# Edges sorted by tile: runs of 48 records in batches of 16 columns in place of one scatter per column

## Chip, cores and metric

The kernel runs on one core of a Trainium2 chip. The metric is the device time of one execution in microseconds; a profiled execution gives the trace. Engines: PE (TensorE matmul), PEld (its weight loads), DVE (VectorE), ACT (ScalarE), POOL (GpSimd), SP (SyncE, which here issues DMAs).

## What is computed

Four layers over one graph of N = 12500 nodes with 256 features and E = 200000 edges; the edges are drawn at random and arrive sorted by dst. The part around the change:

```
e_ob  = sigmoid(s_src[src] + s_dst[dst] + att_b)        # 4 heads
ev    = exp(e_ob - max(e_ob))
denom = segment_sum(ev, src);  attn = ev / denom[src]
heads = [segment_sum(attn[:, l:l+1] * h_em[dst], src) for l in range(4)]
...                                                     # dense layers with experts
msgs  = edge_weight[:, None] * feats[dst]
agg   = segment_sum(msgs, src) / segment_sum(edge_weight, src)[:, None]
...                                                     # dense layers, choice of half the nodes
```

Both sums run over the edges of one source node, so the kernel sorts the edges by tile (128 source nodes) once and uses the order twice.

## The kernel before

The program is a row of blocks, each with a barrier at its end: `setup`, `bucket` (the sort), `unpack`, `layer0`, `layer1`, `select`.

`setup` loads the edges as 128 partitions by EJ = 1568 columns, computes for each the tile (src >> 7) and the row, counts the edges of each of the 98 tiles (DVE, one pass over the edges per tile), and gives each tile max(count, 2048) slots; `base_f` holds where they start, `cuts` and `rounds_i` how many units of 512 slots the layers visit. POOL clears a copy of the sorted records (three strided memsets, L275 to L277), which SP writes to DRAM.

`bucket` finds the slot of each edge. Its loop has 98 iterations of 16 columns. Per column DVE makes a one-hot of the tile (L483), PE adds a matmul with `before` to running counts in PSUM (L578), DVE multiplies counts and one-hot and sums to the slot (L498), PE adds the rest of the column (L571). ACT packs records of 3 words (row, weight, dst; L606), and POOL scatters one column per indirect DMA, 128 records of 12 bytes (L468):

```
with pool.Fori(0, EJ // SLOTS) as k:
    ...
        for s in range(h * HALF, (h + 1) * HALF):
            nc.gpsimd.indirect_dma_start(core.sorted, bass.IndirectOffsetOnAxis(ap=slot_at[:, s:s + 1], axis=0),
                                         rec[:, s, :], None).then_inc(scattered[h], 16)
```

The same iteration computes one tile of a node table beside it: DVE normalizes 128 nodes (`node_norm`: L518 to L523, with the 12 steps of L135 to L141, each waiting for the one before), PE transposes (L587), ACT copies (`xnt`, L613), PE multiplies (L591), DVE adds a bias and splits a score into three bf16 parts (`node_row`, L535 to L544); SP stores the row. The order on each engine is the order of the code; semaphores tie the engines together. `Chain.link` is an instruction followed by a wait for it on its own engine.

`unpack` reads the records back, splits them into planes (L754 to L756), turns the row numbers by PE and ACT (L766, L774) and stores three arrays. `layer0` and `layer1` then gather the rows of the dst nodes 128 at a time (POOL, L635) and sum them by one-hot matmuls, unit by unit; a unit that two tiles share is visited for each.

Of the kernel before, what the change touches and what calls it, by code (L numbers as in the profile page):

```python
# [6 lines left out]
I32 = mybir.dt.int32  # L7
# [40 lines left out]
REC = 3  # L48
# [37 lines left out]
class Core:  # L86


    def __init__(self, nc, ctx, io):
# [16 lines left out]
        self.sorted = dram("sorted", [P * CS, REC])  # L106
# [4 lines left out]
    def sorting_constants(self, ctx):  # L111
        self.not_before = self.sb("not_before", [P, P], BF16, ctx)
        self.iota_f = self.sb("iota_f", [P, P], ctx=ctx)
        self.base_f = self.sb("base_f", [P, T + 1], ctx=ctx)
        self.base2_f = self.sb("base2_f", [P, T + 1], ctx=ctx)
# [28 lines left out]
class Edges:  # L144


    def __init__(self, core):
        words = flat(core.rows[:, :, :])
        part = lambda n: words[:, n * EJ:(n + 1) * EJ]
        self.src, self.dst, self.tmp = part(0).bitcast(I32), part(1).bitcast(I32), part(2).bitcast(I32)  # L150
        self.weight, self.row, self.tile, self.junk = part(3), part(4), part(5), part(6)
# [49 lines left out]
def setup(core, w):  # L201
    nc, io = core.nc, core.io
    with ExitStack() as ctx:
# [35 lines left out]
        def _(sp):  # L239
# [4 lines left out]
            sp.wait_ge(cleared, 3)  # L244
            sp.dma_start(core.sorted.rearrange("(p c) r -> p c r", p=P), core.records()).then_inc(sorted_cleared, 16)
# [8 lines left out]
        def _(pool):  # L254
# [4 lines left out]
            for t in (core.before, core.not_before, core.ones_f):  # L259
                nc.gpsimd.memset(t[:], 1.0).then_inc(masks, 1)  # L260
            pool.wait_ge(masks, 5)
            for t in (core.ident_f,):
# [5 lines left out]
            nc.gpsimd.affine_select(out=core.not_before[:, :], in_=core.not_before[:, :], compare_op=ALU.is_ge,  # L268
                                    fill=0.0, base=0, pattern=[[-1, P]], channel_multiplier=1).then_inc(consts_ready, 1)
# [8 lines left out]
            pool.wait_ge(consts_ready, 7)  # L278
            pool.wait_ge(cleared, 3)

        @block.vector
        def _(dve):
# [12 lines left out]
            ch.link(dve.tensor_copy(e.row, e.src))  # L295
# [13 lines left out]
            ch.link(dve.tensor_scalar(nslots[:, :], totals_ps[:, 0:T + 1], float(MIN_SLOTS), None, ALU.max))  # L309
# [13 lines left out]
            ch.link(dve.tensor_scalar(core.base_f[:, T:T + 1], core.base_f[:, T:T + 1], float(LOOK * CHUNKS[0] * P), None, ALU.add))  # L323

            ch.link(dve.tensor_tensor(core.base2_f[:, :], core.base_f[:, :], bcast_ps[:, 0:T + 1], ALU.add))

        @block.tensor
        def _(pe):
            pe.wait_ge(consts_ready, 7)
# [32 lines left out]
            nc.tensor.matmul(totals_ps[:, 0:T + 1], core.ones_f[:, :], hist[:, 1, :], start=False, stop=True)  # L362
            nc.tensor.matmul(bcast_ps[:, 0:T + 1], core.ones_f[:, :], hist[:, 0, :], start=True, stop=True)\
# [28 lines left out]
def bucket(core, w):  # L392

    nc, io = core.nc, core.io
    with ExitStack() as ctx:
        sem = lambda n: core.sem(ctx, n)
        onehot_ready, ranks_psum, rank_read = sem("onehot_ready"), sem("ranks_psum"), sem("rank_read")
        slots_ready, recs_ready = sem("slots_ready"), sem("recs_ready")  # L400
# [3 lines left out]
        col_own, node_own, act_own = sem("col_own"), sem("node_own"), sem("act_own")  # L404
        rest_psum, halves = sem("rest_psum"), sem("halves")

        onehot = core.sb("onehot", [P, 4, T + 1], BF16, ctx)
        rank_junk = core.sb("rank_junk", [P, 4, T + 1], ctx=ctx)
        slot_f = core.sb("slot_f", [P, 2, HALF], ctx=ctx)
        slot_i = core.sb("slot_i", [P, 2, HALF], I32, ctx)  # L410
        slot_p = core.sb("slot_p", [P, 2, HALF], I32, ctx)
        slot_at = core.sb("slot_at", [P, SLOTS], U32, ctx)
        rec = core.sb("rec", [P, SLOTS, REC], ctx=ctx)
# [9 lines left out]
        counts_ps = core.ps(ctx, "counts_ps", [P, 2, 512])  # L423
        xnt_ps = core.ps(ctx, "xnt_ps", [P, 512])
        table_ps = core.ps(ctx, "table_ps", [P, 512])
        e = core.edges
        x_v = io["x"].rearrange("(t p) d -> t p d", p=P)
        tab_v = core.tab0.rearrange("(t p) d -> t p d", p=P)
        block = ctx.enter_context(nc.Block())
        COL_STEPS = 2 * 3  # L430
        NORM_STEPS = 3 + 12 + 1
        NODE_STEPS = NORM_STEPS + 5

        @block.sync
        def _(sp):
# [21 lines left out]
            for h in range(2):  # L457
                sp.wait_ge(scattered[h], 16 * HALF * (EJ // SLOTS))

        @block.gpsimd  # L460
        def _(pool):
            with pool.Fori(0, EJ // SLOTS) as k:
                for h in range(2):
                    pool.wait_ge(recs_ready, 2 * k + (h + 1))
                    pool.wait_ge(slots_ready, 2 * k + (h + 1))
                    pool.sem_inc(halves, 1)
                    for s in range(h * HALF, (h + 1) * HALF):
                        nc.gpsimd.indirect_dma_start(core.sorted, bass.IndirectOffsetOnAxis(ap=slot_at[:, s:s + 1], axis=0),  # L468
                                                     rec[:, s, :], None).then_inc(scattered[h], 16)
# [1444 lines left out]
```

## Time and profile before

| | us |
|---|---|
| median of 3 runs (7201.09 to 7207.41) | 7204.22 |
| profiled execution | 7235.09 |
| its span, first to last instruction | 7233.3 |
| DVE busy | 4156.1 (57%) |
| POOL busy | 4665.3 (64%) |
| PE busy | 4657.8 (64%) |

Busy shares are means over stages with different limits, so the stages have to be read apart. A group of instructions gives its count, busy time, mean duration, and the idle time ahead of it with what ended it.

### The profile page before, as it was taken

How to read it: one execution, taken by the hardware profiler on the slowest of the kernel's cores; microseconds unless marked ns; L12 is line 12 of the kernel's file. 1: busy time of each engine (PE TensorE's matmuls, PEld its weight loads, DVE VectorE, ACT ScalarE, POOL GpSimd, SP SyncE). 2: the span in 40 equal slices, each digit the busy share in tenths (PEclk: the TensorE clock that was granted, in tenths of full speed). 3: DMA queues.
4: the chain of work that ended last, by engine and by line, in shares of the span. 5: the costliest groups of instructions: out<-in, count | busy, mean ns of one | idle time of the engine just before them, and what ended most of it. 6: DMA issues, size and time to landing. Idle time of an engine off the chain costs nothing. (4 is left out here: it accounts for less than half of the span.)

```text
span 7233.3 us, 120274 instructions
## 1 busy us (share of the span) xinstructions
PE 4657.8 (64%) x19638; PEld 3132.5 (43%) x19639; DVE 4156.1 (57%) x16418; ACT 929.9 (13%) x2644; POOL 4665.3 (64%) x4775
## 2 busy tenths in 40 slices
PE   0133333333333488888888888885998999899980
PEld 0022212212212355555555555553666666666650
DVE  7755555555555466666666666663444444444433
ACT  0000000000000022222222222220111111111110
POOL 0277777777777576666666666645777777777730
PEclk9999999999999799998999899887999999999995
DMA  1000000000000322222222222233333333333324
GB/s 50 4 9 9 9 9 9 9 9 9 9 9 8 92 60 57 53 55 55 56 59 52 56 55 56 55 45 100 112 110 110 110 110 112 110 110 110 110 63 139
DMA packets 342474, 427.74 MB, mean 59 GB/s; under 512 B 171390, under 2 KB 251652, under 8 KB 341512
## 3 DMA queue, kind: packets, MB, share of 16 engines
q0 software_dynamic: 177408, 266.04, 15.6%
q1 hardware_dynamic: 111116, 106.07, 4.9%
q10 hardware_dynamic: 53628, 52.77, 2.2%
q14 instruction: 295, 2.42, 0.1%
q8 instruction: 27, 0.44, 0.0%
HBM read 370.37 MB, written 54.15 MB: 59 GB/s over the span
## 5 line engine op out<-in xcount | busy, mean ns | idle before, releaser
L635 POOL DMA_INDIRECT ring<-tab,idx x3184 | 3141.4, 987 | 1350.0 <-issue 920.8
L468 POOL DMA_INDIRECT sorted<-rec,slot_at x1568 | 1506.7, 961 | 838.2 <-issue 526.4
L1150 PE MATMUL agg_ps<-msg,onehot 128*128 x3944 | 1225.6, 453 | 259.0 <-DVE msg L919 129.9
L1452 DVE TENSOR_SCALAR onehot<-niota,nrow,weight 128x128 f32<-128x128 f32 x1972 | 669.1, 362 | 1046.7 <-PE agg_ps L1567 926.0
L1567 PE MATMUL agg_ps<-ring,onehot 128*128 x3944 | 1002.5, 403 | 214.0 <-SPq L1428 158.3
L1150 PEld LDWEIGHTS agg_ps<-msg,onehot 128*128 128x128 f32 x3944 | 797.4, 217 | 531.8 <-issue 423.1
L1567 PEld LDWEIGHTS agg_ps<-ring,onehot 128*128 128x128 f32 x3944 | 755.6, 198 | 456.4 <-issue 352.4
L571 PE MATMUL counts_ps<-onehot,not_before 128*128 128x101 bf16 x1568 | 386.7, 267 | 558.3 <-DVE slot_f L498 558.3
L483 DVE TENSOR_SCALAR onehot<-iota_f,rows 128x101 bf16<-128x101 f32 x1568 | 403.8, 284 | 467.6 <-PE counts_ps L571 371.1
L578 PE MATMUL counts_ps<-onehot,before 128*128 128x101 bf16 x1568 | 384.3, 272 | 294.2 <-DVE onehot L483 294.1
L919 DVE TENSOR_TENSOR msg<-ring,msg (+1 forms) x792 | 512.9, 689 | 79.4 <-ACT msg L1255 46.4
L571 PEld LDWEIGHTS counts_ps<-onehot,not_before 128*128 128x128 bf16 x1568 | 163.5, 104 | 776.5 <-DVE slot_f L498 760.7
L893 DVE TENSOR_TENSOR onehot<-niota,nrow 128x256 f32<-128x256 f32 x986 | 412.5, 425 | 146.1 <-PE agg_ps L1150 117.2
L498 DVE CUSTOM_DVE_ANT_0 rank_junk<-counts_ps,onehot 128x101 f32<-128x101 f32 x1568 | 374.9, 258 | 180.9 <-PE counts_ps L578 177.7
L1575 PE MATMUL bank<-w_dn,h 128*128 128x256 f32 x1600 | 368.8, 384 | 1.6 <-ACT h L1666 1.6
L1575 PE MATMUL bank<-xt,w_up 128*128 128x512 f32 x800 | 365.2, 600 | 1.7 <-ACT xt L1660 1.7
L587 PE MATMUL xnt_ps<-ident_f,xn_node 128*128 128x128 f32 x196 | 67.4, 448 | 438.6 <-DVEq L525 438.6
L1575 PEld LDWEIGHTS bank<-w_dn,h 128*128 128x128 f32 x1600 | 309.1, 194 | 49.5 <-ACT h L1666 3.2
L578 PEld LDWEIGHTS counts_ps<-onehot,before 128*128 128x128 bf16 x1568 | 178.1, 116 | 321.2 <-DVE onehot L483 310.5
L887 DVE TENSOR_SCALAR onehot_t<-chunk_rows,nindex (+1 forms) x397 | 143.3, 361 | 292.4 <-issue 205.9
L1133 PEld LDWEIGHTS score_ps<-s_src,onehot_t 128*128 (+1 forms) x1980 | 132.9, 100 | 379.5 <-issue 310.6
L1133 PE MATMUL score_ps<-s_src,onehot_t 128*128 (+1 forms) x1980 | 171.3, 173 | 190.5 <-DVE onehot_t L887 187.9
(258 smaller groups left out, 4942.6 us busy)
## 6 DMA issues: line engine op xcount, KB each, us to landing
chunk_rows<-chunk_row_numbers SPq DMA_DIRECT2D x101, 512.0 KB
ring<-tab,idx POOLq DMA_INDIRECT x3184, 2.5
sorted<-rec,slot_at POOLq DMA_INDIRECT x1568, 2.1
xb<-in_x ACTq DMA_DIRECT2D x25, 512.0 KB
tab<-rows ACTq DMA_DIRECT2D x25, 512.0 KB
base<-x ACTq DMA_DIRECT2D x25, 512.0 KB
base<-base SPq DMA_DIRECT2D x25, 512.0 KB, 4.6
out_rows<-base ACTq DMA_DIRECT2D x25, 512.0 KB, 5.6
```

The source lines that it names most:

```text
L468: nc.gpsimd.indirect_dma_start(core.sorted, bass.IndirectOffsetOnAxis(ap=slot_at[:, s:s + 1], axis=0), rec[:, s, :], None).then_inc(scatte ...
L483: dve.tensor_scalar(onehot[:, c % 4, :], core.iota_f[:, 0:T + 1], e.half(e.tile, c % 2)[:, bass.ds(k * HALF + (h * HALF + c) // 2, 1)], No ...
L498: dve.tensor_tensor_reduce(out=rank_junk[:, c % 4, :], in0=counts_ps[:, c % 2, 0:T + 1], in1=onehot[:, c % 4, :], scale=1.0, scalar=0.0, o ...
L571: nc.tensor.matmul(counts_ps[:, c % 2, 0:T + 1], core.not_before[:, :], onehot[:, c % 4, :], start=False, stop=True, skip_group_check=True ...
L578: nc.tensor.matmul(counts_ps[:, c % 2, 0:T + 1], core.before[:, :], onehot[:, c % 4, :], start=False, stop=True, skip_group_check=True).th ...
L635: core.nc.gpsimd.indirect_dma_start(ring[:, slot, 0:width], None, table, bass.IndirectOffsetOnAxis(ap=idx[:, slot:slot + 1], axis=0))\
L893: dve.tensor_tensor(onehot[:, 2 * half:2 * half + 2, :], core.niota[:, odd, :].unsqueeze(1).broadcast_to([P, 2, P]), core.nrow[:, bass.ds( ...
L919: dve.tensor_tensor(m[:, :, 0:HEADS * HD].rearrange("p c (h d) -> p c h d", h=HEADS), ring[:, bass.ds((q % RING) * CH + c, 2), 0:HD].unsqu ...
L1150: nc.tensor.matmul(out, onehot[:, c, :], msg[:, bass.ds(q % 2, 1), c, :].rearrange("p a m -> p (a m)"), start=place == "first" and c == 0, ...
L1452: dve.tensor_scalar(onehot[:, c, :], core.niota[:, i % 2, :], core.nrow[:, bass.ds(q * CH + c, 1)], weight[:, bass.ds(q * CH + c, 1)], ALU ...
L1567: last = nc.tensor.matmul(out, onehot[:, c, :], ring[:, bass.ds((q % RING) * CH + c, 1), :].rearrange("p a d -> p (a d)"), start=place == ...
L1575: last = nc.tensor.matmul(out, a, b, start=(n == 0), stop=(n == len(pairs) - 1))
```

## The change

A batch is again 16 columns, but it is treated at once. DVE makes the one-hot of all 16 columns (128x16x98), PE sums 16 matmuls with `before` into the rank over the partitions ahead (`ranks_ps`), and DVE counts equal tiles in earlier columns of its own partition (`same`, `ahead`). One product with the one-hot and one reduction give the rank of each edge in its tile and batch. `delta` marks that rank among 48; two products spread code and weight over the 48 ranks. 16 f32 matmuls of the widened one-hot (copied by ACT) with the spread leave, for each tile on its partition, a run of 48 records of two words (code = (row + 1) * 16384 + dst, and weight) and its count. POOL writes 128 runs with one indirect DMA per batch, at a running place (`go`); the next run overwrites the unused end of the last, so POOL waits for each to land before the next. A tile gets count + 48 slots, at least 2048. After the 98 batches the largest count decides how often the edges are passed over again; the loop for that runs at least once, with one pair of batches. `unpack` takes the code apart and transposes three planes in place of one.

On DVE, this stands where the rank of a column was found (before, the inner part of a half of 8 columns):

```order
L498 ISA rank_junk,slot_f<-counts_ps,onehot 128x101 [waits col_own,onehot_ready,ranks_psum]
L498 ISA slot_f 128x1
L482 REGISTER_ALU
L483 ISA [waits rest_psum]
L483 TENSOR_SCALAR onehot<-iota_f,rows 128x101
```

The same place after, once per 16 columns (`rows` is the memory that holds the edges):

```order
L566 TENSOR_TENSOR product<-ranks_ps,onehot 128x1568 [waits onehot_ready,ranks_psum]
L569 TENSOR_REDUCE rank<-product 128x16 [waits picked]
L72 REGISTER_ALU
L570 TENSOR_TENSOR rank<-rank,ahead 128x16 [waits col_own]
L72 REGISTER_ALU
L571 TENSOR_TENSOR delta<-window,rank 128x768 [waits col_own]
L72 REGISTER_ALU
L574 ISA [waits runs_psum,col_own]
L574 TENSOR_TENSOR spread<-delta,rows 128x16x48
L576 ISA
L576 TENSOR_TENSOR spread<-delta,rows 128x16x48
```

Sixteen multiply-and-sum steps and 16 one-hots became five long operations and a short one.

On DVE behind the norm, before:

```order
L523 TENSOR_SCALAR xn_node<-x_node,mv,rstd 128x256 [waits xnt_psum]
L68 REGISTER_ALU
L482 REGISTER_ALU [waits node_own]
L483 ISA [waits rest_psum]
L483 TENSOR_SCALAR onehot<-iota_f,rows 128x101
```

And after, where the address of the run of the batch before is made:

```order
L616 TENSOR_SCALAR xn_node<-x_node,mv,rstd 128x256 [waits xnt_psum]
L72 REGISTER_ALU
L72 REGISTER_ALU [waits node_own]
L595 TENSOR_SCALAR at<-place 128x1 [waits left,counts_ready,go_own]
L596 TENSOR_TENSOR most<-most,counts 128x1
L599 TENSOR_TENSOR place<-place,counts 128x1
L72 REGISTER_ALU
L564 REGISTER_ALU [waits go_own]
L566 TENSOR_TENSOR product<-ranks_ps,onehot 128x1568 [waits onehot_ready,ranks_psum]
```

A wait for `counts_ready` now stands between the norm and the product.

On PE, one column before (two of these per tile are replaced by the node table's four matmuls):

```order
L571 MATMUL counts_ps<-onehot,not_before 128x101 [waits rank_read]
L577 REGISTER_ALU
L578 MATMUL counts_ps<-onehot,before 128x101 [waits onehot_ready]
L585 REGISTER_ALU
L587 MATMUL xnt_ps<-ident_f,xn_node 128x128 [waits xn_ready]
```

One batch after:

```order
L700 MATMUL ranks_ps<-onehot,before 128x98 [waits picked,onehot_ready]
L700 MATMUL ranks_ps<-onehot,before 128x98 x15
L712 REGISTER_ALU
L714 MATMUL xnt_ps<-ident_f,xn_node 128x128 [waits xn_ready]
L714 MATMUL xnt_ps<-ident_f,xn_node 128x128
L718 MATMUL table_ps<-w_small,xnt_node 128x72 [waits xnt_ready]
L718 MATMUL table_ps<-w_small,xnt_node 128x72
L703 REGISTER_ALU
L708 MATMUL runs_ps<-spread,wide 128x97 [waits cnt_read,run_ready,codes_ready,wide_ready]
L708 MATMUL runs_ps<-spread,wide 128x97 x15
```

The node table moved between the ranks and the runs of the same batch.

The diff, cut to its core:

```diff
-REC = 3
+REC = 2
+RUN = 48
...
-            nc.gpsimd.memset(core.records()[:, :, 0:1], -1.0).then_inc(cleared, 1)
-            nc.gpsimd.memset(core.records()[:, :, 1:2], 0.0).then_inc(cleared, 1)
-            nc.gpsimd.memset(core.records()[:, :, 2:3], 0.0).then_inc(cleared, 1)
+            nc.gpsimd.memset(core.records()[:, :, :], 0.0).then_inc(cleared, 1)
...
-            ch.link(dve.tensor_copy(e.row, e.src))
+            ch.link(dve.tensor_scalar(e.code, e.src, 1.0, float(CODE), ALU.add, ALU.mult))
+            dve.wait_ge(edges_loaded, 32)
+            ch.link(dve.tensor_tensor(e.code, e.code, e.dst, ALU.add))
...
-            ch.link(dve.tensor_scalar(nslots[:, :], totals_ps[:, 0:T + 1], float(MIN_SLOTS), None, ALU.max))
+            ch.link(dve.tensor_scalar(nslots[:, :], totals_ps[:, 0:T + 1], float(RUN), float(MIN_SLOTS), ALU.add, ALU.max))
...
+            pair(0, 0, False)
+            with eng.Fori(1, TR // 2) as k:
+                pair(2 * k, 2 * k, False)
+            end()
...
+            with eng.Fori(0, rounds) as r:
+                begin(r)
+                with eng.Fori(0, pairs) as k:
+                    pair(r * TR + 2 * k + TR, 2 * k, True)
...
+            nc.gpsimd.memset(wide[:, :, :, :], 0.0).then_inc(consts2, 1)
...
+                    if not (at_start(v) and h == 0):
+                        pool.wait_ge(scattered[1 - h], v * 8 + 16 * h)
+                    pool.sem_inc(left, 1)
+                    pool.wait_ge(at_ready, v + (h + 1))
+                    pool.wait_ge(run_ready, v + (h + 1 + EARLY))
+                    pool.sem_inc(issued, 1)
+                    nc.gpsimd.indirect_dma_start(runs_v, bass.IndirectOffsetOnAxis(ap=at[:, h:h + 1], axis=1),
+                                                 run[:, h, :], None).then_inc(scattered[h], 16)
...
+                dve.tensor_tensor(onehot[:, h, :, :], core.iota_f[:, 0:TR].unsqueeze(1).broadcast_to([P, SLOTS, TR]),
+                                  tiles.unsqueeze(2).broadcast_to([P, SLOTS, TR]), ALU.is_equal).then_inc(onehot_ready, 1)
+                ch.link(dve.tensor_tensor(same[:, :, :], tiles.unsqueeze(2).broadcast_to([P, SLOTS, SLOTS]),
+                                          tiles.unsqueeze(1).broadcast_to([P, SLOTS, SLOTS]), ALU.is_equal))
+                ch.link(dve.tensor_tensor(same[:, :, :], same[:, :, :], earlier[:, :, :], ALU.mult))
+                ch.step(dve.tensor_reduce(ahead[:, :], same[:, :, :], mybir.AxisListType.X, ALU.add))
+                middle()
...
+                def middle(h):
+                    def run_it():
+                        node_norm(v + h)
+                        if h == 1:
+                            go(v, 0, False)
+                        elif not at_start(v):
+                            go(v - 1, 1, False)
...
+                act.wait_ge(runs_psum, n + (1 + EARLY))
+                act.wait_ge(cnt_read, n + 1)
+                nc.scalar.activation(counts[:, h:h + 1], runs_ps[:, h, 2 * RUN:2 * RUN + 1], ACT.Copy).then_inc(counts_ready, 1)
...
+            ch.link(dve.tensor_copy(code.rearrange("p (b e) -> p b e", b=blocks), raw[:, :, :, 0]))
+            ch.link(dve.tensor_scalar(nrow_f.bitcast(I32), code, CODE - 1, None, ALU.bitwise_and))
+            ch.link(dve.tensor_copy(dst_f, nrow_f.bitcast(I32)))
+            ch.link(dve.tensor_scalar(code, code, 14, None, ALU.logical_shift_right))
```

## Rows read from the trace of the kernel before

**Rows 1.** Busy time by stretch: us, PE, PEld, DVE, ACT, POOL, PEclk, DMA.

```profile
300.00:2362.00 2062.00, 713.42 (x3728) 412.68 (x3728) 1214.34 (x7448) 108.93 (x686) 1506.54 (x1568) 1.00 0.05 9
2412.00:4924.00 2512.00, 2042.17 (x8424) 1319.02 (x8424) 1655.79 (x5067) 544.79 (x1442) 1610.93 (x1602) 0.89 0.24 54
```

**Rows 2.** Groups by line, POOL, the sort: busy us, mean ns, idle before.

```profile
L468 POOL DMA_INDIRECT sorted<-rec,slot_at x1568 | 1506.7, 961 | 838.2 <-issue 526.4 <-DVE slot_at L508 290.5 <-ACTq L610 21.3
```

**Rows 3.** Groups by line and shape, DVE, the whole span.

```profile
L919 DVE TENSOR_TENSOR msg<-ring,msg x790 | 511.6, 689 | 78.7 <-ACT msg L1255 45.7 <-PE agg_ps L1150 23.6 <-issue 1.3
L498 DVE CUSTOM_DVE_ANT_0 rank_junk<-counts_ps,onehot 128x101 f32<-128x101 f32 x1568 | 374.9, 258 | 180.9 <-PE counts_ps L578 177.7
L902 DVE TENSOR_REDUCE own_score<-score_ps 128x16 f32 x395 | 79.1, 200 | 0.0
L997 DVE TENSOR_TENSOR agg<-agg,den 128x1024 f32<-128x1024 f32 x25 | 30.5, 1220 | 0.4 <-DVE h L988 0.4
```

**Rows 4.** Timeline of one iteration of the sort: start us, us, instruction, idle before.

```profile
2330.79 0.23 DVE L535 TENSOR_TENSOR row<-table_ps,w_small_bias 128x72 f32 x1
...
2332.95 0.93 DVE L483 TENSOR_SCALAR onehot<-iota_f,rows 128x101 bf16<-128x101 f32 x4 [0.64 <-DVE s_src L544]
...
2339.84 0.43 DVE L518 BATCH_NORM_STATS2 stats<-x_node 128x6 f32 x1 [0.20 <-issue]
...
2343.08 0.41 DVE L523 TENSOR_SCALAR xn_node<-x_node,mv,rstd 128x256 f32 x1
2343.60 0.29 PEld L587 LDWEIGHTS xnt_ps<-ident_f,xn_node 128*128 128x128 f32 x2 [4.64 <-DVEq L525]
...
2344.33 0.38 ACT L613 ACTIVATE xnt_node<-xnt_ps 128x256 f32<-128x256 f32 x1 [12.13 <-PE xnt_ps L587]
```

**Rows 5.** PE: timeline rows of setup, then groups by line and shape.

```profile
13.89 3.58 PE L346 MATMUL fold_ps<-att_t,lin_t 128*128 128x4 f32 x16 [0.76 <-ACT att_t L377]
...
294.89 0.75 PE L361 MATMUL totals_ps<-hist,ones_f 128*128 128x101 f32 x2 [275.74 <-DVEq L305]
...
295.87 0.63 PE L363 MATMUL bcast_ps<-hist,ones_f 128*128 128x101 f32 x2
...
L571 PE MATMUL counts_ps<-onehot,not_before 128*128 128x101 bf16 x1568 | 386.7, 267 | 558.3 <-DVE slot_f L498 558.3
L1133 PE MATMUL score_ps<-s_src,onehot_t 128*128 x1772 | 152.3, 173 | 147.1 <-DVE onehot_t L887 145.0 <-issue 1.8
...
L1567 PEld LDWEIGHTS agg_ps<-ring,onehot 128*128 128x128 f32 x3944 | 755.6, 198 | 456.4 <-issue 352.4
L571 PEld LDWEIGHTS counts_ps<-onehot,not_before 128*128 128x128 bf16 x1568 | 163.5, 104 | 776.5 <-DVE slot_f L498 760.7
L591 PEld LDWEIGHTS table_ps<-w_small,xnt_node 128*128 128x128 f32 x392 | 90.8, 321 | 85.6 <-ACT xnt_node L613 85.6
```

**Rows 6.** Timeline of unpack and of the first work of layer 0.

```profile
2371.68 0.34 SPq L742 DMA_DIRECT2D rows<-sorted  x1
2386.43 2.29 DVE L754 TENSOR_SCALAR nrow<-rows 128x3200 f32<-128x3200 f32 x1 [33.20 <-DMA rows<-sorted]
...
2390.78 0.60 ACT L774 ACTIVATE rows<-rows_ps 128x512 bf16<-128x512 f32 x1 [0.26 <-PE rows_ps L766]
...
2394.20 0.92 SPq L747 DMA_DIRECT2D chunk_row_numbers<-rows  x1
2405.95 1.28 ACT L1242 ACT_TABLE_LOAD   x1 [11.95 <-PEq L728]
```

**Rows 7.** Timeline of setup: the first pass over the edges and a memset.

```profile
6.06 12.06 DVE L292 TENSOR_SCALAR rows<-rows 128x1568 int32<-128x1568 int32 x1 [3.62 <-DMA rows<-in_src]
...
12.97 4.32 POOL L277 MEMSET rows<- 128x3200 f32 x1
```

**Rows 8.** POOL's gathers in both layers: the line, and layer 1's first in the timeline.

```profile
L635 POOL DMA_INDIRECT ring<-tab,idx x3184: 942/949/1989, 2412.3 to 6956.2; - x199
...
4941.00 0.95 POOL L635 DMA_INDIRECT ring<-tab,idx  x1 [16.61 <-DMA idx<-dsts]
```

More of the change, by code:

```diff
@@ new lines, in _ @@
+            ps.step(dve.tensor_scalar(limits[:, :], core.iota_f[0:1, 0:WINDOWS], float(RUN), float(RUN), ALU.mult, ALU.add))
+            ps.step(dve.memset(most[:, :], 0.0))
+            ps.wait()
+            dve.sem_inc(start_ready, 1)
+            dve.wait_ge(start_psum, 1)
+            ps.link(dve.tensor_scalar(start[:, :], small_ps[:, 0:1], -float(JUNK), None, ALU.add))
+            ps.link(dve.tensor_copy(place[:, :], start[:, :]))
+            ps.step(dve.memset(skipped[:, :], 0.0))
+            ps.wait()
@@ L545, in node_row, with pair @@
                 assert NORM_STEPS + ch.n == NODE_STEPS, ch.n
-            def iteration(k, first):
-                columns(k, 0, first)
-                node_norm(k, first)
-                columns(k, 1, first)
-                node_row(k, first)
-            iteration(0, True)
-            with dve.Fori(1, TR) as k:
-                iteration(k, False)
+            def pair(v, b, again):
+                def middle(h):
[5 more added lines that the diff above has]
+                            go(v - 1, 1, False)
+                    return idle if again else run_it
+                for h in range(2):
+                    batch(v, b, h, middle(h))
+                    if again:
+                        go(v + h, h, True)
+                    else:
+                        node_row(v + h)
@@ L583, in _, with batch @@
-            with pe.Fori(0, TR) as k:
-                columns(k, 0)
+            pe.sem_inc(ranks_psum, EARLY)
+            pe.sem_inc(runs_psum, EARLY)
+            pe.wait_ge(start_ready, 1)
+            nc.tensor.matmul(small_ps[:, 0:1], first_row[:, :], core.ones_f[0:1, 0:1], start=True, stop=True).then_inc(start_psum, 1)
+            def batch(v, h, middle):
+                pe.wait_ge(onehot_ready, v + (h + 1))
+                pe.wait_ge(picked, v + (h + 1))
+                for c in range(SLOTS):
+                    last = nc.tensor.matmul(ranks_ps[:, h, 0:TR], core.before[:, :], onehot[:, h, c, :], start=c == 0, stop=c == SLOTS - 1)
+                last.then_inc(ranks_psum, 1)
+                middle()
+                pe.wait_ge(wide_ready, v + (h + 1 + EARLY))
+                pe.wait_ge(codes_ready, v + (h + 1))
+                pe.wait_ge(cnt_read, v + (h + 1))
+                pe.wait_ge(run_ready, v + (h + 1))
+                for c in range(SLOTS):
+                    last = nc.tensor.matmul(runs_ps[:, h, 0:2 * RUN + 1], wide[:, h, c, :], spread[:, h, c, :], start=c == 0, stop=c == SLOTS - 1)
+                last.then_inc(runs_psum, 1)
@@ L593, in _, with pair, end @@
                 last.then_inc(table_psum, 1)
-                columns(k, 1)
+            def pair(v, b, again):
+                for h in range(2):
+                    batch(v, h, idle if again else lambda: table(v + h))
+            def end():
+                pe.wait_ge(most_ready, 1)
+                nc.tensor.transpose(small_ps[0:1, P:2 * P], most[:, :], core.ident_f[:, :]).then_inc(most_psum, 1)
+                pe.wait_ge(over_ready, 1)
+                nc.tensor.matmul(small_ps[:, 2 * P:2 * P + 1], core.ones_f[0:1, :], over[:, 3:4], start=True, stop=True)\
+                    .then_inc(over_psum, 1)
@@ L596, in _ @@
+            passes(pe, pair, end, idle)
         @block.scalar
         def _(act):
[L598 to L613 removed]
@@ L622, in gather_rounds @@
+            passes(act, pair, lambda: take_run(TR - 1, 1), idle)
 def gather_rounds(core, pool, layer, idx_ready, used, used_count, gathered, table, width, idx, ring):
```

346 lines of the change are left out of this document (213 added, 133 removed).

## The prediction

> **What bounds the kernel now.** The time by stage comes first [rows 1]: of 7233 us the sort by tile (bucket) takes 2062 and layer 0 takes 2512. In the sort, POOL is the engine whose line adds up to the stage: 1568 indirect DMAs of 0.961 us, and 526.4 us of "issue" idle ahead of 1497 of them (0.35 us each) [rows 2]. Together that is 2033 of the 2062 us; the 290.5 in that row is the setup stage. DVE is busy for 1214 of the 2062 and PE for 713, so both wait for POOL. A tile of nodes costs 16 scatters, about 21 us. The chain of waits on the page says nothing here, since it holds only the end of the program.
>
> **What the change removes.** All 1568 scatters of 128 records go; 98 scatters of runs and two more of an empty pass remain, about 1 us of POOL each. POOL no longer bounds the sort. What is late next must be worked out for DVE and PE.
>
> **DVE's batch.** The trace shows no operation of 1568 elements on two tensors. The nearest rows are 689 ns for 512 elements and 1220 for 1024 [rows 3], so 1.04 ns per element and 157 ns fixed. One of 1568 costs 1.79 us, one of 768 costs 0.96, one of 256 costs 0.42. For the reduction, a 48-element one takes 200 ns [rows 3], that is (200 − 157)/48 = 0.9 ns per element; I take 1.79 us for 1568, with 1.6 below. The batch, from the end of the second spreading product to the same point one batch later:
> - the row of the table: from 2330.79 to 2332.31 (2332.95 less the idle 0.64) is 1.52 us [rows 4], with 0.15 ahead of it;
> - loop and registers: 0.64 once per loop round [rows 4], now every second batch, and 0.25 in the other: 0.45;
> - onehot 1.79; same, its mask and its sum 0.42 each with links, 1.28 together;
> - the norm, from 2339.84 to the end of xn_node at 2343.49, is 3.65 us [rows 4], and 0.2 ahead: 3.85;
> - a new wait: the address step (go) needs counts, which ACT reads only after it has copied xnt. That chain is in the trace: xn_node ends at 2343.49, the transposes start at 2343.60, xnt starts at 2344.33 and takes 0.38 [rows 4]; one more small ACT copy of 0.2 and 0.05 each for two semaphores give 1.5 us. Behind it on DVE stand product, reduction and the spread, and PE waits for those;
> - go 0.6; product 1.89; reduction 1.83; rank 0.21; delta 1.00; the two products 1.11 and 0.87 with registers and overlap.
>
> Sum: 0.15 + 1.52 + 0.45 + 1.79 + 1.28 + 3.85 + 1.5 + 0.6 + 1.89 + 1.83 + 0.21 + 1.0 + 1.98 = 18.05 us. About 17.2 if the reduction is at its lower bound and register steps hide; about 20 if each of some 12 register and semaphore steps costs the 0.2 us more that stand before it in the slower rows. I take 18.0.
>
> By the Trainium skill ("VectorE: DVE Perf Modes", The perf-mode tier table) a two-tensor operation runs twice as fast when everything is bf16 in SBUF. No row here shows one. Only the masking of same qualifies; 0.13 us less per batch would make the total some 13 us lower.
>
> **PE beside it.** After the spread PE runs 16 f32 matmuls of 97 columns, each two load-and-multiply pairs, then 16 bf16 ranks of the next batch, then the transposes that DVE's new wait needs. Three f32 matmuls of 101 columns, six pairs, lie between 294.89 and 296.50 [rows 5]; taking off 0.48 for the last leaves 0.226 us per pair. Sixteen pairs of 4 columns need 3.58 us, 0.22 each [rows 5], so the weight load sets the pitch and the multiply lies under the next load. Runs: 31 × 0.226 + 0.48 = 7.5 us. Ranks: a bf16 load is 104 ns [rows 5], so 16 need 1.7. With 0.1 to start, PE is free 9.3 us after the spread; xn is ready after 0.15 + 1.52 + 0.45 + 1.79 + 1.28 + 3.85 = 9.0. They tie: 0.3 us of PE, up to 25 us in all, may show. The forecast takes 0 and the range takes it in; each further us on PE would be a us on the path.
>
> The column of the granted clock shows 1.00, the 2.4 GHz level, in the sort [rows 1]. Still the f32 weight load takes 321 ns there (L591) against 198 in layer 1 [rows 5]. I therefore price PE by the slower rows; at the faster ones the tie ends in DVE's favour.
>
> ACT's widening copy of 1568 elements (about 1.5 us at the 0.60 us for 512 of [rows 6]) lies under the norm. The POOL wait for the scatter before has 14 us of slack at a few us of landing.
>
> **The sort as a whole.** Before: 300.3 to the first DMA of unpack at 2371.68 [rows 6], 2071 us. After: entry 8 us (clearing wide, 4096 elements at up to the 4.3 us per 3200 of [rows 7], then a small matmul); first batch 14; 97 × 18.0 = 1746; exit 61. The exit is 7.6 for the last runs, 5.5 of maxima, 2 of register loads, then the loop that never runs zero times: two batches without the middle, each 10.6 us of DVE plus 7.5 of PE plus 1.0 for go, 38 together; then landing and the barrier, 8. Sum 1829, a gain of 242. Drawing the reference's inputs as its setup does gives at most 40 records of one tile in a batch, under the 48, so the second pass stays at this one pair.
>
> **The other stages.**
> - Setup: the 12.06 us of L292 end with the last of three memsets of 4.3 us [rows 7]. Now there is one memset; about 5 us less after the new addition of 1.8. From −10 to +3.
> - Unpack: 34.3 us now, from 2371.68 to 2405.95 [rows 6], of which the load is 14.75. After: 3.3 MB instead of 4.9, 11.8; then ACT empties 21 PSUM groups at 0.86 us (0.60 and 0.26 idle [rows 6]), 18, where it had seven; the last two stores after it 12. About 42: +8.
> - More slots: each tile now gets its count plus 48, at least 2048. From the same inputs the slots go from 202606 to 205708 and the gathers from 3184 [rows 8] to 3248; of the 64 only 48 lie ahead of the last unit that is used. Layer 1: POOL's gathers run from 4941.0 to the last at 6956.2 [rows 8], 1.27 us for each of 1584, so 24 cost 31 us. Layer 0: 493 visits of a unit become 499; the stage's 2512 us [rows 1] over 493 is 5.1 us each, so 6 cost 31, at least 0 if the dense work covers them. Together +62, from 31 to 75.
>
> Sum: −242 − 5 + 8 + 62 = −177 us. The profiled execution took 7235.1 us, 1.8 more than its span, and lies 31 above the median of 7204.2; taken off the median, 7204 − 177 = **7027 us**.
>
> **The rivals.**
> 1. PE sets the batch. If a weight load can't lie under the multiply before it, a pair is 0.22 plus the stream of 97 columns. Bf16 rows give 267 ns for 101 columns and 173 for 12 [rows 5], 1.06 ns per column, about 0.1, and up to 0.16 for f32; with 0.13, 32 pairs need 11.5, PE is free at 13.3 and each batch grows by 4.2: 7027 + 407 = 7434, slower. It decides from 1.8 us per batch (177/97). Against it: the 0.226 at 101 columns and 0.22 at 4. The Trainium skill ("TensorE: Matmul & The Clock Gate", Part 3: Packing small matmuls — row/col tiling) states that loads overlap multiplies in flight only in other row groups; here all use the whole array. By that the load would be bare; the two rows disagree with it. Chance 0.10.
> 2. DVE's steps are dearer: gaps of the 0.2 kind before nearly every step, 19.5 per batch: 7027 + 146 = 7173. For it: L483's 0.64 idle [rows 4]; against it: linked steps of the norm fit 14 of them into 3.65 us. Chance 0.12.
> 3. DVE is cheaper: product and onehot, with one bf16 side, run at twice the rate, 1.6 less per batch: 6870. Against it: L498 reads an f32 and a bf16 side and takes 258 ns for 101 elements [rows 3], 1.0 ns each. Chance 0.04.
> 4. The change doesn't do what it says: some batch has over 48 of a tile and the second pass runs over all 49 pairs, about 98 × 19 = 1860 more, near 8890. The count of 40 speaks against it. Chance 0.01.
>
> **How the numbers follow.** The forecast has 0.70: 17.2 to 19.2 us per batch and the bounds of the other costs, 6920 to 7150. Rivals 1 to 4 have 0.10, 0.12, 0.04 and 0.01, and 0.03 is left for costs that no row shows. From 6870 to 7175 the range takes in rival 3 and three quarters of rival 2 as well, 0.83 in all. Within 0.2%, 14 us around 7204, a measurement of this kernel can't tell from no change. Faster: 0.70 + 0.04 + 0.09 of rival 2 = 0.83. Same: the 0.03 at the upper edge of rival 2. Slower: 0.10 + 0.01 + 0.03 = 0.14.
>
> **What would show it.** In the profile after: POOL nearly idle in the sort; the distance between two L557 onehots near 18 us; DVE idle once per batch, ahead of the address step, for 1.5 us with ACT's counts as releaser. PE's first transposes following DVE's xn at once says tie or DVE; waiting after it for the ranks says PE (rival 1). 3248 gathers. The forecast is wrong if that distance is above 20 us, if a product costs other than 1.8 us, or if the empty pass is longer than 40 us.

## The result, and the profile after

The kernel after takes 6927.6 us (median of four executions, 6923.3 to 6928.7) against 7203.6 before: a ratio of 0.9615, 95% interval 0.9599 to 0.9632. The forecast was 7027 us with a range of 6870 to 7175. The sign and the mechanism held; the gain is 276 us where 177 were forecast, so the time lies at the low end of the inner range of 6920 to 7150.

The page of the profiled execution after, first two parts (busy time of each engine; the span in 40 slices, tenths):

```profile
span 6926.6 us, 114196 instructions
PE 4812.3 (69%) x21471; PEld 3516.3 (51%) x21472; DVE 4316.8 (62%) x12322; ACT 1040.5 (15%) x2382; POOL 3294.5 (48%) x3370
...
DVE  7777777777755666666666666644444444444434
...
POOL 0000000000006766666666666627777777777740
PEclk9966666666667889998999989978999999999995
```

POOL is empty in slices 2 to 12, the sort, and DVE stands at seven tenths. The groups by line show the same: of the scatters of [rows 2] a hundred are left, and the gathers are the 3248 that were counted.

```profile
L787 POOL DMA_INDIRECT ring<-tab,idx x3248 | 3184.3, 980 | 1385.1 <-issue 932.7 <-DVE msg L1080 373.5 <-DMA idx<-dsts 40.8
L514 POOL DMA_INDIRECT sorted<-run,at x100 | 96.9, 969 | 1651.1 <-DVEq L600 1628.0 <-issue 23.1
```

The windows by stage after (columns as in [rows 1]): the sort, layer 0, layer 1, the selection.

```profile
293.50:2056.40 1762.90, 821.08 (x5393) 768.45 (x5393) 1339.89 (x3284) 210.34 (x398) 100.84 (x103) 0.67 0.04 12
2093.50:4618.00 2524.50, 2072.66 (x8496) 1336.42 (x8496) 1670.62 (x5093) 546.46 (x1451) 1632.50 (x1632) 0.89 0.24 55
4618.00:6740.00 2122.00, 1864.90 (x7341) 1366.14 (x7342) 989.45 (x3115) 268.96 (x500) 1552.30 (x1619) 0.96 0.39 109
6740.00:6926.60 186.60, 34.08 (x127) 27.40 (x127) 75.48 (x293) 1.90 (x4) 0.21 (x1) 0.55 0.44 141
```

One batch after, as the timeline has it (start, duration, engine, line, operation; in brackets the idle time ahead and what ended it):

```profile
1004.56 0.95 DVE L576 TENSOR_TENSOR spread<-delta,rows 128x768 f32<-128x768 f32 x1
1005.67 5.79 PE L708 MATMUL runs_ps<-spread,wide 128*128 128x97 f32 x32 [7.11 <-issue]
...
1007.60 1.79 DVE L557 TENSOR_TENSOR onehot<-iota_f,rows 128x1568 bf16<-128x1568 f32 x1 [0.40 <-DVE s_src L637]
1009.31 0.42 DVE L559 TENSOR_TENSOR same<-rows 128x256 bf16 x1
...
1009.76 0.29 DVE L561 TENSOR_TENSOR same<-same,earlier 128x256 bf16<-128x256 bf16 x1
...
1010.43 0.42 DVE L611 BATCH_NORM_STATS2 stats<-x_node 128x6 f32<-128x256 f32 x1
...
1011.30 0.88 PE L700 MATMUL ranks_ps<-onehot,before 128*128 128x98 bf16 x16
1013.62 0.41 DVE L616 TENSOR_SCALAR xn_node<-x_node,mv,rstd 128x256 f32<-128x256 f32 x1
...
1014.15 0.44 PE L714 MATMUL xnt_ps<-ident_f,xn_node 128*128 128x128 f32 x2 [1.96 <-DVEq L618]
1014.62 0.38 ACT L759 ACTIVATE xnt_node<-xnt_ps 128x256 f32<-128x256 f32 x1 [3.68 <-PE xnt_ps L714]
1014.90 0.17 ACT L744 ACTIVATE counts<-runs_ps 128x1 f32<-128x1 f32 x1
...
1015.16 0.15 DVE L595 TENSOR_SCALAR at<-place 128x1 uint32<-128x1 f32 x1 [1.13 <-ACT counts L744]
...
1015.89 1.79 DVE L566 TENSOR_TENSOR product<-ranks_ps,onehot 128x1568 f32<-128x1568 f32 x1 [0.40 <-DVE place L599]
...
1017.72 1.79 DVE L569 TENSOR_REDUCE rank<-product 128x16 f32<-128x1568 f32 x1
...
1019.75 0.96 DVE L571 TENSOR_TENSOR delta<-window,rank 128x768 f32<-128x768 f32 x1
1020.85 0.96 DVE L574 TENSOR_TENSOR spread<-delta,rows 128x768 f32<-128x768 f32 x1
1021.73 0.95 DVE L576 TENSOR_TENSOR spread<-delta,rows 128x768 f32<-128x768 f32 x1
```

Read it by DVE: its largest hole in this batch is 1.13 us ahead of the address step L595, with ACT's counts as releaser; the others are 0.40 or less. PE waits 1.96 us for DVE's xn before its transposes. DVE sets the batch; experiments 2 and 4 test that.

The profiled executions, cut at the same instructions in both (the sort runs from SP's first load of x_node to unpack's first DMA; a layer from its first to its last aggregation matmul):

| stage | before | after | change | forecast |
|---|---|---|---|---|
| to the start of the sort | 300.3 | 293.5 | −6.8 | −5 |
| sort | 2071.4 | 1762.9 | −308.5 | −242 |
| unpack | 34.3 | 37.1 | +2.8 | +8 |
| unpack's end to layer 0's first matmul | 21.8 | 18.6 | −3.2 | 0 |
| layer 0 | 2427.5 | 2447.3 | +19.8 | +31 |
| between the layers | 92.6 | 92.7 | +0.1 | 0 |
| layer 1 | 2027.4 | 2047.8 | +20.4 | +31 |
| last stage, to the end | 258.0 | 226.7 | −31.3 | 0 |
| sum | 7233.3 | 6926.6 | −306.7 | −177 |

The last line but one is no part of the change. The selection writes its 25 output tiles through two buffers, and its loads fall into one of two rhythms. DVE's waits for them, as the groups by line show, in after and in the first experiment with the counts first (same program in that stage, span 6897.7):

```profile
L2006 DVE SCALAR_TENSOR_TENSOR base<-rows,mask,base 128x256 f32<-128x256 f32 x100 | 41.7, 481 | 63.6 <-DMA base<-base 63.6
```

```profile
L2006 DVE SCALAR_TENSOR_TENSOR base<-rows,mask,base 128x256 f32<-128x256 f32 x100 | 41.7, 479 | 95.1 <-DMA base<-base 95.1
```

The profiled execution of before had the slow rhythm (94.8 us of waiting there), which is the 31 us by which it lies above its own median. Against the median the change is −306.7 + 31.3 = −275.4, near the 276 that the medians give. What picks the rhythm, no run here shows.

### The profile page after: what moved, and what is told of

The parts are those of the page before. It is cut to its first block and busy times, and to the rows that moved or that the text cites. A ratio compares the mean times of both kernels' runs of the same rounds, so it can differ in the third digit from the quotient of the medians.

```text
span 6926.6 us, 114196 instructions
## 1 busy us (share of the span) xinstructions
PE 4812.3 (69%) x21471; PEld 3516.3 (51%) x21472; DVE 4316.8 (62%) x12322; ACT 1040.5 (15%) x2382; POOL 3294.5 (48%) x3370
## 5 line engine op out<-in xcount | busy, mean ns | idle before, releaser
L787 POOL DMA_INDIRECT ring<-tab,idx x3248 | 3184.3, 980 | 1385.1 <-issue 932.7
L1613 DVE TENSOR_SCALAR onehot<-niota,nrow,weight 128x128 f32<-128x128 f32 x1996 | 687.4, 366 | 1048.2 <-PE agg_ps L1728 928.3
L708 PE MATMUL runs_ps<-spread,wide 128*128 128x97 f32 x3200 | 628.4, 385 | 700.9 <-issue 700.9
L708 PEld LDWEIGHTS runs_ps<-spread,wide 128*128 128x128 f32 x3200 | 614.6, 300 | 713.9 <-issue 713.9
L514 POOL DMA_INDIRECT sorted<-run,at x100 | 96.9, 969 | 1651.1 <-DVEq L600 1628.0
L1736 PE MATMUL bank<-xt,w_up 128*128 128x512 f32 x800 | 367.1, 603 | 1.7 <-ACT xt L1821 1.7
L752 ACT ACTIVATE wide<-onehot 128x1568 f32<-128x1568 bf16 x100 | 151.3, 1513 | 1412.0 <-DVE onehot L557 1412.0
L1317 PE MATMUL bank<-xt,w_up 128*128 128x512 f32 x600 | 279.7, 604 | 0.0
L1409 ACT ACTIVATE th<-z (+1 forms) x403 | 86.3, 214 | 1077.1 <-DVE z L1069 1064.0
L1736 PEld LDWEIGHTS bank<-xt,w_up 128*128 128x128 f32 x800 | 156.7, 196 | 159.4 <-issue 152.3
L301 DVE TENSOR_SCALAR_CACHE_REDUCE rows<-rows,iota_f 128x784 f32<-128x784 f32 x202 | 199.9, 1027 | 43.5 <-DVE hist L304 43.2
```

The lines of the kernel that those rows point to most:

```text
L301: lp.step(dve.tensor_scalar(e.half(e.junk, g), e.half(e.tile, g), core.iota_f[:, bass.ds(t, 1)], None, ALU.is_equal, ALU.add, accum_out=co ...
L708: last = nc.tensor.matmul(runs_ps[:, h, 0:2 * RUN + 1], wide[:, h, c, :], spread[:, h, c, :], start=c == 0, stop=c == SLOTS - 1)
L752: nc.scalar.activation(wide[:, h, :, 0:TR], onehot[:, h, :, :], ACT.Copy).then_inc(wide_ready, 1)
L787: core.nc.gpsimd.indirect_dma_start(ring[:, slot, 0:width], None, table, bass.IndirectOffsetOnAxis(ap=idx[:, slot:slot + 1], axis=0))\
L1317: last = nc.tensor.matmul(out, a, b, start=(n == 0), stop=(n == len(w_blocks) - 1))
L1613: dve.tensor_scalar(onehot[:, c, :], core.niota[:, i % 2, :], core.nrow[:, bass.ds(q * CH + c, 1)], weight[:, bass.ds(q * CH + c, 1)], ALU ...
```

## Experiments

Sort lengths are read from each run's trace, cut as above; they are free of the last stage's two rhythms, and two traces of the same program differ by up to 1.4 us in them (after has 1762.9 and 1764.3). The edits are shown in short form.

**1. The slots alone.** The kernel before with one edit:

```diff
-nslots = max(totals, MIN_SLOTS)
+nslots = max(totals + 48, MIN_SLOTS)
```

> The kernel before with one edit: every tile gets 48 slots more, nothing else. It prices the added slots alone. Theory A, the traces of before and after compared: a unit that is added costs what its eight matmuls take on PE, 3.3 us in layer 0 and 3.4 in layer 1 (first to last aggregation matmul: 2427.5 us before and 2447.3 after, 2027.4 and 2047.8, six units more in each), so 20 + 20 = 40 us, about 7244 us. Theory B, the prediction: the mean per unit and per gather, 31 + 31 = 62, about 7266. Theory C: the profiled executions differ by only 6 us from the start of layer 0 to the end, so the slots are nearly free, about 7210. C would need the last stage (226.7 us after against 258.0 before, from the last aggregation matmul on) to be shorter because of the change; by A that is a rhythm of that stage's stores, which the profiled execution of before had and its other executions had not, since it lies 31 us above their median.

Measured: 7248.5 us against 7201.8, ratio 1.0068, interval 1.0045 to 1.0091, so 32 to 66 us. Theory C is out. Layer 0 grew by 19.3 us and layer 1 by 25.1, 44 together; the time alone does not tell 40 from 62, the stages speak for 40. This trace had the fast rhythm at its end (227.2 us) with the sort of before: the short last stage needs no change to the sort.

**2. The counts first.** ACT reads counts and run of the batch before, then xnt:

```diff
+if h == 1: take_run(v, 0)
+elif not at_start(v): take_run(v - 1, 1)
 act.wait_ge(xnt_psum, ...)
 nc.scalar.activation(xnt, xnt_ps, Copy)
-if h == 1: take_run(v, 0)
-elif not at_start(v): take_run(v - 1, 1)
```

> The kernel after, where ACT reads the counts and the run of the batch before ahead of its copy of xnt. The 1.13 us that DVE waits at the address step for ACT's counts should be gone. Theory A, DVE sets the batch: 17.34 becomes about 16.2 us, 97 times, so 109 us less than after, about 6819 us, and DVE then has no wait over 0.3 us in a batch. Theory B, PE sets the batch or is within a few tenths of it: the wait moves to the product (for the ranks) or to the row of the table (for the matmul behind xnt), under 40 us less, 6890 or more.

Measured: 6872.9 us, ratio 0.9530 to before (0.9502 to 0.9558); the sort 1691.7, 71.2 shorter. The mechanism of theory A, at two thirds of the size: 0.73 us a batch. The trace shows what stayed:

```profile
1017.29 0.41 DVE L616 TENSOR_SCALAR xn_node<-x_node,mv,rstd 128x256 f32<-128x256 f32 x1
1017.82 0.44 PE L714 MATMUL xnt_ps<-ident_f,xn_node 128*128 128x128 f32 x2 [1.86 <-DVEq L618]
1018.04 0.15 DVE L595 TENSOR_SCALAR at<-place 128x1 uint32<-128x1 f32 x1 [0.34 <-DVE xn_node L616]
```

The address step still starts 0.34 us behind xn (0.47 in the next batch), with DVE itself as releaser. So 0.4 of the 1.13 us "waiting for ACT" were DVE's own register and semaphore steps, which the wait had covered. PE still waits 1.86 us for xn.

**3. The same again, beside after on one chip.**

> The kernel after once more, unchanged, beside the next two on one chip. The last stage (from the last aggregation matmul of layer 1 to the end) took 227 us or 257 to 260 in the profiles so far, whatever the kernel, by the rhythm of its stores. Theory A: that is the same program in two rhythms, so this kernel shows either, its sort again 1763 us and its time 6924 to 6929, or 6955 to 6960 with the slow rhythm. Theory B: the short last stage belongs to the change; then never above 6935.

> Again the kernel after with ACT's counts and run read ahead of xnt, on the chip of the run beside it. Theory A: its sort is 71 us shorter than that of after, 1691.7 as in the first run, because of the 1.13 us before the address step 0.4 are DVE's own register and semaphore steps, which stay, and 0.73 x 97 = 71 go: 6857 with the short last stage. Theory B: the 55 us between the medians are all there is: 6873.

Measured: after 6932.5 us (6923.9 to 6962.6), sort 1764.3; counts first 6865.1 (6859.8 to 6872.1), sort 1692.1, 72.2 shorter. The last stage took 228.0 and 228.8 us; the same counts-first program had 259.9 in experiment 2. Theory A in both: two rhythms of one program, and 72 us of gain. That after's execution of 6962.6 us had the slow rhythm is argued, since it was not the profiled one; for counts first both rhythms stand in traces. Counts first is the fastest kernel of this study, 0.953 of before in both runs (here 0.9514 to 0.9546, below all of after's interval of 0.9604 to 0.9657).

**4. More work on PE.** Ahead of the 16 runs of a batch, 4 or 16 of the same matmuls, overwritten by the real ones:

```diff
+for c in range(n):   # n = 4, then 16
+    matmul(runs_ps[h], wide[:, h, c], spread[:, h, c], start=c == 0, stop=c == n - 1)
 for c in range(SLOTS):
     last = matmul(runs_ps[h], wide[:, h, c], spread[:, h, c], ...)
```

> The kernel after with 4 f32 matmuls more ahead of the 16 runs of each batch, on the same operands and then overwritten. In the trace PE waits 1.9 us for xn in a batch. Theory A, DVE sets the batch: the 4 cost 8 pairs of 0.18 us, 1.45 us, and lie in that wait: within 10 us of after, 6918 to 6938. Theory B, the prediction's tie at the slower rows (0.226 us per pair, PE free 0.3 us behind xn): each batch grows by 1.8, 98 times, about +176, 7104.

> The kernel after with the 16 runs of each batch multiplied twice, the first result overwritten. Theory A, DVE sets the batch and PE has 1.9 us to spare: 32 pairs more at 0.18 us are 5.8 us, of which 3.9 show, 98 times, and 2 x 5.8 in the empty pass: about +394, 7322 us. Theory B, PE has nothing to spare: 5.8 x 98 + 12 = +580, 7508. A pair at the 0.226 us of the rows of setup would give 7.2 us a batch, +5.3 under theory A, about 7455.

Measured: with 4, 6929.4 us and a sort of 1763.7, against 1762.9: nothing. With 16, 7108.8 us and a sort of 1944.3, +181.4, less than half of theory A's 394. As theory A says, PE has room for the 4 and not for the 16; but the pairs were priced wrong. The trace of the doubled kernel (L708 the additional 32 pairs, L710 the real ones):

```profile
1000.07 7.11 PE L708 MATMUL runs_ps<-spread,wide 128*128 128x97 f32 x32 [7.11 <-issue]
...
1006.98 3.77 PE L710 MATMUL runs_ps<-spread,wide 128*128 128x97 f32 x32
...
1010.59 0.89 PE L700 MATMUL ranks_ps<-onehot,before 128*128 128x98 bf16 x16
...
1012.29 0.15 DVE L595 TENSOR_SCALAR at<-place 128x1 uint32<-128x1 f32 x1 [3.87 <-ACT counts L746]
```

The first 32 pairs take 7.11 us, 0.22 each, the next 32 only 3.77, 0.118 each: PE gets faster within a burst. The same two stretches by granted clock (us, PE busy, PEclk, DMA share, GB/s):

```profile
1000.07:1006.98 6.91, 6.91 (x32) 0.50 0.08 24
1007.18:1010.75 3.57, 3.57 (x37) 1.00 0.00 0
```

PE had been idle for 7.11 us, in which the clock fell, and the burst starts at 0.50, the 1.2 GHz level; the real pairs run at 1.00, the 2.4 GHz level. In after the same step falls inside the 32 pairs of a batch: 0.50 from 1005.67 to 1009.77, 0.97 from there to their end. So the price of PE's second set is 3.8 us, not 5.8. The batch shown is at the upper end: the first set takes 5.5 to 7.1 us in the batches around it, and the wait at the address step, here 3.87 us, is 2.90 on average (266.4 us for the 92 that the trace keeps), against 1.18 in after (115.2 for 98). That is 1.7 us a batch, some 168 of the 181; the rest lies in the exit, where the second set runs three times more.

**5. The weights on POOL.** DVE spreads the codes, POOL the weights, PE waits for both:

```diff
 delta = (window == rank)
+delta_ready += 1
 spread[codes] = delta * code          # DVE
-spread[weights] = delta * weight      # DVE
+spread[weights] = delta * weight      # POOL, after delta_ready
```

> The kernel after, where POOL, idle in the sort, takes the product of the weights and DVE only that of the codes; PE waits for both. Theory A: the two run side by side. DVE's path loses 0.87 us a batch, and a POOL product of 768 elements, 0.7 to 1.4 us by the 0.86 ns per element of its memset of 4096, ends within the 1.9 us that PE has to spare: 98 times 0.87, about 85 us less in the sort, 1678 instead of 1763, 6843 in all. Theory B: the two exclude each other. If POOL comes first, DVE's product of the codes starts up to 1.4 us late, and the sort is between 0 and 50 us longer than with A's rival taken away, that is 1763 to 1815, 6928 to 6980. By the Trainium skill (SBUF — State Buffer, Summary: rules for kernel authors, and the section on the two sides of SBUF) a DVE operation with two inputs in SBUF and a GpSimd one that reads SBUF block each other; by that it would be theory B. No row of before or after shows it.

Measured: 6973.0 us, ratio 0.9685 (0.9649 to 0.9722), the sort 1783.6, 20.7 longer. Theory B. The two products of one batch and of the next:

```profile
1011.49 0.96 DVE L585 TENSOR_TENSOR spread<-delta,rows 128x768 f32<-128x768 f32 x1 [0.28 <-DVE delta L581]
1011.50 2.27 POOL L510 TENSOR_TENSOR spread<-delta,rows 128x768 f32<-128x768 f32 x1 [3.57 <-DVEq L584]
...
1028.39 1.46 POOL L510 TENSOR_TENSOR spread<-delta,rows 128x768 f32<-128x768 f32 x1 [3.54 <-DVEq L584]
1028.40 2.27 DVE L585 TENSOR_TENSOR spread<-delta,rows 128x768 f32<-128x768 f32 x1 [0.29 <-DVE delta L581]
```

Whichever starts 0.01 us later takes 2.27 us, the other 0.96 (DVE, as in after) or 1.46 (POOL). They exclude each other. By the Trainium skill (SBUF — State Buffer, Summary: rules for kernel authors) a DVE operation with two inputs in SBUF and a GpSimd one that reads SBUF do just that; the trace agrees. The two orders alternate, with 16.9 and 18.1 us from one product of the codes to the next, 17.5 on average. Not all of the 20.7 us is exclusion: the edit's additional semaphore step doubles the idle time ahead of the product of the codes, from 0.14 to 0.28 us, which makes 14 us over the batches. Of theory A's 85 us those 14 would still have left some 71.

**6. No second pass.**

```diff
-with eng.Fori(0, rounds) as r:
-    begin(r)
-    with eng.Fori(0, pairs) as k:
-        pair(r * TR + 2 * k + TR, 2 * k, True)
```

> The kernel after without the second pass, which for these inputs finds nothing left to sort but runs over one pair of batches all the same; the loop is left out, the test for it stays. Theory A, the prediction: that pass is on the path alone and costs 38 us, so 6889, and the sort 1725 instead of 1763. Theory B: the end of the sort waits for the last scatters to land anyway, and half or more of it is cover: 19 us or less, 6909 or more.

Measured: 6890.5 us, ratio 0.957 (0.9535 to 0.9604); the sort 1721.7, 41.2 shorter. Theory A: the pass that sorts nothing is all on the path. Its own rows in after take 38 us, from 2006.5 to 2044.5. The 41 are just past the 40 that the prediction named as a sign of being wrong; the additional 3 are register loads and small steps ahead of the pass, which without it lie under the landing of the last scatter: from that scatter to unpack's first load both traces have 12 us. It can't be dropped for other inputs, since only the count of 40 records makes it empty here.

**7. The one-hot in bf16.** First with the 16 columns innermost, then in the old layout:

```diff
-onehot[c, t] = iota_f[t] == tile_f[c]   # f32 in, bf16 out, t innermost
+onehot[t, c] = iota_w[t, c] == tile_b[c]   # bf16 in, c innermost; its readers stride
```

> The kernel after with the one-hot comparison in bf16 on both sides: node tiles and a widened iota are kept as bf16, and the one-hot is laid out with the 16 columns innermost, so that no operand is constant along the innermost axis; product, widening copy and ranks read it with a stride. Theory A: the comparison runs at the rate of the masking of same in the trace of after (0.29 us for 256 elements where the f32-reading one takes 0.42): 1568 elements in about 0.98 us instead of 1.79, 0.8 us a batch, 98 times about 79 less, 3 more at the entry, 6851, the sort 1687. Theory B: an operand that is repeated over the middle axis keeps the slow rate, or the strided reads of the one-hot cost it back (product above 1.79, ranks above 0.89, widening above 1.51): 6925 or more.

Measured: 7078.3 us, ratio 0.9835 (0.9798 to 0.9873), the sort 1906.8, 143.9 longer. Both halves of the expectation happened, in the groups by line:

```profile
L561 DVE TENSOR_TENSOR onehot<-iota_w,tile_b 128x1568 bf16<-128x1568 bf16 x100 | 97.5, 975 | 58.8 <-DVE s_src L641 56.2 <-issue 1.1 <-DVE place L686 0.7
...
L756 ACT ACTIVATE wide<-onehot 128x1568 f32<-128x1568 bf16 x100 | 308.9, 3089 | 1446.1 <-DVE onehot L561 1446.1
...
L570 DVE TENSOR_TENSOR product<-ranks_ps,onehot 128x1568 f32<-128x1568 f32 x100 | 295.7, 2957 | 42.4 <-DVE place L603 38.2 <-PE ranks_ps L704 4.0 <-DVE xn_node L620 0.2
```

The comparison fell to 0.98 us, as in theory A. But each reader that now steps 32 bytes from element to element pays: the product 2.96 instead of 1.79, the widening copy 3.09 instead of 1.51, the ranks on PE 3.02 instead of 0.88. The 0.81 won is less than the 1.17 lost in the product alone, and late ranks on PE lengthen the wait as well: PE goes from the ranks to the transposes without idle time, and DVE's mean wait for the counts is 2.13 us instead of 1.18. Theory B.

> The one-hot in bf16 and the counts read ahead of xnt together. Theory A, DVE sets the batch in each: the gains add, 71 us of the sort (1762.9 to 1691.7 as measured with the counts alone) and 76: sort about 1616, 6781 in all. Theory B: with 1.5 us less on DVE per batch, PE's 1.9 us to spare go, the ranks or the transposes come late, and the sum falls short by 20 us or more, 6800 or above.

Measured: 6913.6 us, the sort 1741.2. The gains don't add: 49.5 us more than counts first alone. The time is on theory B's side, but by another route than it names. DVE did not get shorter, since its product takes 2.97 us, and PE's ranks now end last ahead of that product, which waits 0.50 us where it waited 0.39. Against the strided kernel alone counts first won 165.6 us (1906.8 to 1741.2), since there the wait for the counts was longer.

> The kernel after with node tiles and iota in bf16 for the one-hot comparison, but the one-hot in its old layout, so that the tile of a column is repeated along the innermost axis, and no other operation sees a stride. Theory A: all operands in 16 bits are enough for the fast rate: the comparison takes 0.98 us as with the columns innermost, 0.81 x 98 = 79 less, sort 1686, 6850. Theory B: an operand that is constant along the innermost axis keeps the slow rate, 1.79 us, and the time is that of after plus 2 to 3 us of entry, 6930.

Measured: 6942.6 us, the sort 1773.4 against 1764.3 beside it; the comparison keeps its 1.792 us. Theory B: 16 bits are not enough where an operand is constant along the innermost axis. By the Trainium skill ("VectorE: DVE Perf Modes", What auto-detection actually checks) the fast mode wants every tensor at 16 bits and with steps of one. Both runs agree for the innermost step: the first run, whose node tiles repeat over the middle axis only, had the fast rate. The 9 us more are 0.09 for the mean batch (17.43 for 17.34) and about 1 at the entry. The 0.09 lies in every second batch, the one that closes a loop round (17.70 for 17.54); where it comes from stays open.

## Why the prediction was right, and where it was off

**What bounds the sort** held. POOL left the path, DVE took it. The distance of two batches is 17.34 us (97 of them from the first spread's end at 312.8 to the last at 1994.9), forecast 18.0. That is 64 of the 98 us that the forecast missed; the added slots are another 22, and unpack, setup and the gap ahead of layer 0 together ten.

**The batch, term by term** (the row above lasts 17.17 us; the batch that closes a loop round has some 0.37 more, ahead of its onehot):

| step | forecast | measured |
|---|---|---|
| row of the table | 1.67 | 1.69 |
| loop and registers | 0.45 | 0.58 (0.40 and 0.77) |
| onehot | 1.79 | 1.71 |
| same, mask, sum | 1.28 | 1.12 |
| norm | 3.85 | 3.60 |
| wait for ACT's counts | 1.5 | 1.13 |
| go | 0.6 | 0.73 |
| product, reduction, rank | 3.93 | 3.86 |
| delta | 1.0 | 1.10 |
| two products | 1.98 | 1.83 |

The long operations came out at the sizes that were fitted to [rows 3]: 1.79 and 0.96 us. What failed is the sum of small things ahead of and between them. The largest is the term "a new wait", 1.5 for 1.13. PE's transposes start 0.1 us behind xn, as priced. But they were priced by the rows of before, where the two of them took this long (the second line is the table's multiplies behind them):

```profile
2343.60 0.69 PE L587 MATMUL xnt_ps<-ident_f,xn_node 128*128 128x128 f32 x2 [4.48 <-DVEq L525]
2344.77 1.13 PE L591 MATMUL table_ps<-w_small,xnt_node 128*128 128x72 f32 x4 [0.47 <-ACT xnt_node L613]
```

Now the two take 0.44 us, so xnt starts 0.59 us behind xn instead of 0.84, and counts starts 0.28 us behind xnt's start, under its end, where the sum had the two copies one after the other. Experiment 2 shows that even of 1.13 only 0.73 can be won. The mask of same took 0.29 us instead of 0.42. By the Trainium skill ("VectorE: DVE Perf Modes", The perf-mode tier table) two bf16 operands go at twice the rate; the trace agrees, by the 0.13 us that the prediction priced beside its sum.

**PE beside it**: the step that called a tie failed. It priced all 32 pairs at 0.226 us and the ranks at 1.7 us, PE free 9.3 us after the spread. Measured: 5.79 and 0.88 us, PE free 6.7 us after it, DVE's xn ready after 8.5. The doubled runs show why: 0.22 us is the price at a granted clock of 0.50, where a burst starts, and 0.118 that at 1.00, where it ends. Choosing the slow rows was safe for the sign (it made rival 1 likelier than it was), but it put 25 us of PE into the range that did not come.

**Rival 1**, PE sets the batch, is out: it needed 0.35 us per pair, and no burst went above 0.22. The rule that was weighed there, that loads overlap multiplies only in other row groups (the Trainium skill, "TensorE: Matmul & The Clock Gate", Part 3: Packing small matmuls — row/col tiling), would have given that price at the pace of [rows 5]. What share of the 0.118 us of the fast pairs is load, these runs don't show. **Rival 2**, dearer steps: the gaps of 0.2 us exist at the row and ahead of the product, not at nearly every step. **Rival 3**, cheaper product and one-hot: both took 1.79. **Rival 4**: the second pass ran over its one pair, 100 scatters instead of 98.

**The rest of the sort**: entry 6.1 us (8), first batch 13.2 (14), exit 61.5 (61), empty pass 38 in the trace (38) and 41 when taken out (experiment 6).

**The added slots**: the term 31 + 31 was mis-sized; it measured 20 + 20, and 19 + 25 in experiment 1. The means that priced it are 5.1 us per unit and 1.27 per gather. That they hold work which comes once per tile or once per ring and which added units don't bring, and that 3.3 us is what the eight matmuls of a unit take on PE, is argued, not shown.

**Setup and unpack**: −6.8 for −5, +2.8 for +8. In unpack ACT empties its 21 groups in 15.1 us (18), the load takes 11.2 (11.8) and the time from the last group to the end 9.5 (12).

**The median**: the 31 us were carried by taking the sum off the median rather than off the profile. That was luck: the choice was right for a reason the prediction did not know, the two rhythms of the last stage.

## What to carry to other kernels

Where a wait has a releaser on another engine, price what can be won by the waiting engine's own steps up to it too: of 1.13 us, 0.40 were its own. Price added units by a difference and not by a stage's mean, and try whether an idle engine's operation can run beside the busy one's before counting on it: POOL was all but idle for 1760 us, and with its help the sort still took 21 us more. Where the profiled execution lies off the median, find the stage that holds the difference before comparing two spans; here it was 31 us that had nothing to do with the change.

## What the hardware showed that was not expected

- PE's pace within a burst: pairs of 0.22 us at its start, 0.118 later in it, of the same shape on the same operands. The granted clock is 0.50 (the 1.2 GHz level) for the first and 1.00 (the 2.4 GHz level) for the second; the sort's 0.67 is a mean of stretches at either level. In the sort of before the column reads 1.00 throughout [rows 1], and yet the table's four pairs took 1.13 us there, against 0.67 in after's batch at 1.00, and the loads 321 ns [rows 5]. After's first batch, at 1.00 as well (301 to 308), has 1.13 too. There the column was no sign of fast rows.
- A 16-bit operand read at a step of 32 bytes cost 1.65 times (DVE), 2.0 times (ACT) and 3.4 times (PE's ranks) its dense price.
- DVE and POOL excluded each other: two products that start 0.01 us apart take 0.96 and 2.27 us with DVE first, or 1.46 and 2.27 with POOL first.
- The selection's loads and stores fall into one of two rhythms, 227 to 230 or 257 to 260 us for the same work, in before and after alike, and both in one program (counts first). What picks one is open.
